# A fused attention and mixture-of-experts layer: another order of work in ten blocks

### Which function is being tuned?

```python
# attention (linear, causal, 16 heads of 8)
q, k, v = silu(x @ Wq), silu(x @ Wk), x @ Wv
q, k = rotary(q), rotary(k)                     # [t*cos, t*sin]
out = ((q @ k.T) * causal_mask) @ v @ Wo
out = out * sigmoid(x @ G1 @ G2)
x = layernorm(x + layernorm(out) * gamma + beta)
# feed-forward: shared expert + 2 of 8 routed experts, 1280 slots each
logits = rms_norm(x) @ router_w.T
top-2 of softmax(logits), weights normalised; slot = running count per expert
routed = sum over experts of w * ((silu(xg @ rg) * (xg @ ru)) @ rd)
shared = (silu(x @ sg) * (x @ su)) @ sd
x = layernorm(x + shared + routed)
```

### Which lines change?

On TensorE the logits move behind the second visit's states, each of three pairs is split so that another product stands between gate and up, the projections come one place earlier or later, and the positions stand ahead of pair 6. VectorE and ScalarE lists follow; VectorE takes the logits, the two best and the choices ahead of the first hidden product. GpSimd's dispatches 1 to 3 and 4 to 7, which were sent in two bursts, each get a wait of their own. Two waits follow from the new order of PSUM bank 1.

```diff
@@ GpSimd
                 if 3 <= b < DIRECT + 2:
+                    q = shared_turn(b)
                     need(gp, pe_av, 4 * b + 1)
                     dispatch(b - 1, (0,))
                     need(gp, pe_S, NS * b + 4)
-                    dispatch(b - 1, (1, 2, 3))
+                    dispatch(b - 1, (1,))
+                    need(gp, pe_av, 4 * b + 2)
+                    dispatch(b - 1, (2,))
+                    need(gp, pe_S, NS * b + 6)
+                    dispatch(b - 1, (3,))
+                    need(gp, pe_gt, 8 * q + 4)
+                    dispatch(b - 1, (4,))
                     first_rstd(b)
-                    need(gp, pe_S, NS * b + 6)
-                    dispatch(b - 1, (4, 5, 6, 7))
+                    need(gp, pe_av, 4 * b + 3)
+                    dispatch(b - 1, (5,))
+                    need(gp, pe_kt, 2 * f + 2)
+                    dispatch(b - 1, (6,))
+                    need(gp, pe_gt, 8 * q + 7)
+                    dispatch(b - 1, (7,))
@@ ScalarE
                     copy_out(b, 0, par)
-                    if b == 2:
-                        silu(f, fp, 1)
                     shared_silu(b, 0)
+                    silu(f, fp, 1)
                     hidden_hi(b, 0)
-                    if b > 2:
-                        silu(f, fp, 1)
                     shared_silu(b, 1)
+                    second_choice(b, par)
+                    copy_out(b, 1, par)
                     hidden_hi(b, 1)
-                    copy_out(b, 1, par)
                     shared_silu(b, 2)
+                    silu(f, fp, 2)
                     hidden_hi(b, 2)
-                    silu(f, fp, 2)
+                    silu(f, fp, 3)
                     shared_silu(b, 3)
-                    silu(f, fp, 3)
+                    values(f, fp, 0)
                     shared_silu(b, 4)
                     hidden_hi(b, 3)
-                    values(f, fp, 0)
                     hidden_hi(b, 4)
-                    values(f, fp, 1)
                     copy_out(b, 2, par)
                     shared_silu(b, 5)
+                    values(f, fp, 1)
+                    hidden_hi(b, 5)
                     keys_by_token()
-                    hidden_hi(b, 5)
                     shared_silu(b, 6)
-                    second_choice(b, par)
                     shared_silu(b, 7)
@@ VectorE
+                    turn(f, fp, 0)
+                    copy_logits(b)
+                    two_best(b)
+                    choices(b, par)
                     shared_hidden(b, 0)
                     mask(b, par, 1)
                     mask_state(b, 3)
                     hidden_lo(b, 0)
+                    gate_norm(b)
                     shared_hidden(b, 1)
-                    turn(f, fp, 0)
-                    gate_norm(b)
-                    gate_moments(b)
                     mask_state(b, 4)
+                    turn(f, fp, 1)
                     hidden_lo(b, 1)
-                    copy_logits(b)
                     shared_hidden(b, 2)
                     mask(b, par, 2)
                     mask_state(b, 5)
+                    turn(f, fp, 2)
                     hidden_lo(b, 2)
-                    turn(f, fp, 1)
                     shared_hidden(b, 3)
-                    turn(f, fp, 2)
+                    gate_moments(b)
+                    shared_hidden(b, 4)
                     turn(f, fp, 3)
-                    shared_hidden(b, 4)
-                    two_best(b)
-                    choices(b, par)
+                    mask_state(b, 6)
                     centre(b)
-                    add_input(b)
-                    mask_state(b, 6)
                     shared_hidden(b, 5)
                     mask(b, par, 3)
+                    add_input(b)
+                    shared_hidden(b, 6)
                     second_moments(b)
-                    shared_hidden(b, 6)
                     mean_square(b)
@@ TensorE, waits of project(f, 1) and of logits
-                    if f - 1 > DIRECT + 2:
+                    if shared_turn(f - 1) is not None:
+                        need(pe, v_lg, f - 2)
+                    elif f - 1 > DIRECT + 2:
                         need(pe, a_kt, 2 * f)
...
-                need(pe, a_silu, 4 * last(b + 1) + 2)
+                need(pe, a_silu, 4 * last(b + 1) + (0 if shared_turn(b) is not None else 2))
@@ TensorE, order (b > 2; for b == 2 the same from logits on)
                         project(f, 0)
                         states_and_out(1)
-                        shared_pair(0)
-                        energies_and_state(1)
-                        project(f, 1)
-                        shared_pair(1)
-                        project_out(b)
                     logits(b)
+                    shared_gate(0)
+                    project(f, 1)
+                    shared_up(0)
+                    energies_and_state(1)
+                    project_out(b)
+                    shared_pair(1)
                     states_and_out(2)
-                    shared_pair(2)
+                    shared_gate(2)
+                    project(f, 2)
+                    shared_up(2)
                     energies_and_state(2)
-                    project(f, 2)
+                    project(f, 3)
                     shared_pair(3)
-                    project(f, 3)
+                    values_projected(0)
                     shared_pair(4)
-                    values_projected(0)
+                    states_and_out(3)
+                    shared_gate(5)
                     values_projected(1)
-                    states_and_out(3)
-                    shared_pair(5)
+                    shared_up(5)
                     energies_and_state(3)
                     keys_turned()
+                    positions(b)
                     shared_pair(6)
-                    positions(b)
                     shared_pair(7)
```

More of the change, by code:

```diff
@@ L2015, in with_feed_forward @@
                         states_and_out(1)
[L2016 to L2020, removed]
-                    logits(b)
+                    logits(b)
+                    shared_gate(0)
[4 more added lines that the diff above has]
+                    shared_pair(1)
                     states_and_out(2)
-                    shared_pair(2)
+                    shared_gate(2)
+                    project(f, 2)
+                    shared_up(2)
                     energies_and_state(2)
-                    project(f, 2)
+                    project(f, 3)
                     shared_pair(3)
-                    project(f, 3)
+                    values_projected(0)
                     shared_pair(4)
-                    values_projected(0)
+                    states_and_out(3)
+                    shared_gate(5)
                     values_projected(1)
-                    states_and_out(3)
-                    shared_pair(5)
+                    shared_up(5)
                     energies_and_state(3)
                     keys_turned()
+                    positions(b)
                     shared_pair(6)
-                    positions(b)
                     shared_pair(7)
```

### What did one profiled run look like?

The page is one execution under the profiler, slowest core; times in us unless marked ns, Lnnn a source line. Parts: engine busy times, 40 slices in busy tenths (PEclk is TensorE's granted clock), DMA queues, the critical chain, the costliest instruction groups (busy, mean ns, idle before and its releaser), DMA issues.

```text
span 841.4 us, 30572 instructions
## 1 busy us (share of the span) xinstructions
PE 783.8 (93%) x12522; PEld 641.0 (76%) x12522; DVE 601.1 (71%) x1946; ACT 353.1 (42%) x742; POOL 403.7 (48%) x375
## 2 busy tenths in 40 slices
PE   5879999999999999999998989997999999999894
PEld 3657777777777777777776767787999999999783
DVE  6577898989889897988988878944444454543674
ACT  6334453545545354454524331323323333323584
POOL 6442243432424334142435454672687878876332
PEclk9999999999999999999999999999999999999997
DMA  5136111212111121111122221214444445433455
GB/s 147 43 107 220 43 45 46 49 34 50 54 44 46 44 53 36 44 54 45 42 71 55 56 49 31 64 52 146 86 64 64 98 95 101 70 51 42 126 147 138
DMA packets 74106, 60.07 MB, mean 71 GB/s; under 512 B 10163, under 2 KB 63722, under 8 KB 73968
## 3 DMA queue, kind: packets, MB, share of 16 engines
q1 hardware_dynamic: 56944, 41.84, 17.7%
q0 software_dynamic: 17024, 16.28, 10.9%
HBM read 23.99 MB, written 28.89 MB: 63 GB/s over the span
## 4 chain that ended last, share of the span: by engine, by line
PE 71%; DVE 15%; issue 8%; DMA 3%; POOL 2%; ACT 1%; DVEq 0%; POOLq 0%; ACTq 0%; SPq 0%
PE bank L1743 6%; PE bank L1745 5%; PE bank L1744 5%; PE energy_and_gate_banks L1743 4%; PE energy_banks L1818 4%; PE bank L2294 4%; PE energy_and_gate_banks L2294 4%; PE energy_and_gate_banks L1843 4%; PE energy_and_gate_banks L1745 3%; PE energy_and_gate_banks L1744 3%; PE energy_banks L1743 3%; PE energy_banks L1745 3%; PE energy_banks L1744 3%; PE bank L1863 2%; PE bank L1777 2%
## 5 line engine op out<-in xcount | busy, mean ns | idle before, releaser
L584 POOL DMA_INDIRECT dispatched_rows<-x,slot x128 | 131.9, 1031 | 174.2 <-PE energy_banks L1818 105.2
L695 POOL DMA_INDIRECT summed_rows<-VP,goal_i x80 | 123.9, 1549 | 43.0 <-issue 22.6
L1030 ACT ACTIVATE sq<-energy_banks 128x512 f32<-128x512 f32 (+1 forms) x96 | 50.6, 527 | 120.0 <-PE energy_banks L1745 118.4
L1178 DVE TENSOR_TENSOR sf<-sf,bank 128x512 f32<-128x512 f32 x88 | 60.3, 686 | 34.9 <-PE bank L1745 33.8
L659 POOL TENSOR_TENSOR rr<-vq,minus_half 128x8 f32<-128x8 f32 x16 | 26.7, 1669 | 104.9 <-DVE vq L1248 104.9
L767 ACT ACTIVATE hidden_rounded<-sf 128x512 fp32r<-128x512 f32 x88 | 55.5, 631 | 41.9 <-DVE sf L1178 41.9
L757 ACT ACTIVATE sf<-energy_and_gate_banks 128x512 f32<-128x512 f32 x88 | 52.7, 599 | 41.6 <-PE energy_and_gate_banks L1745 38.8
L1818 PE MATMUL energy_banks<-EM,VP 64*32 64x64 f32 x4096 | 60.0, 226 | 3.8 <-issue 3.5
L1148 DVE TENSOR_TENSOR EM<-energy_and_gate_banks,causal 128x512 f32<-128x512 f32 x64 | 44.0, 687 | 22.1 <-PE energy_banks L1843 20.1
L730 ACT ACTIVATE sq<-bank 128x512 f32<-128x512 f32 x64 | 38.3, 598 | 41.0 <-PE bank L1745 38.5
L1818 PEld LDWEIGHTS energy_banks<-EM,VP 64*32 64x32 f32 x4096 | 47.7, 105 | 7.8 <-issue 7.2
(11 more groups left out here) (246 smaller groups left out, 2238.4 us busy)
## 6 DMA issues: line engine op xcount, KB each, us to landing
QM<-QT SPq DMA_DIRECT2D x248, 32.0 KB
dispatched_rows<-empty POOLq DMA_DIRECT2D x8, 655.0 KB, 6.6
QM<-dispatched_rows SPq DMA_DIRECT2D x8, 655.0 KB, 5.6
xin<-in_x SPq DMA_DIRECT2D x16, 256.0 KB, 2.8
QM<-summed_rows SPq DMA_DIRECT2D x16, 256.0 KB, 2.9
out_x<-QM SPq DMA_DIRECT2D x16, 256.0 KB, 3.3
summed_rows<-empty SPq DMA_DIRECT2D x13, 256.0 KB, 2.0
dispatched_rows<-x,slot POOLq DMA_INDIRECT x128
```

The source lines that it names most:

```text
L584: g.indirect_dma_start(out=xg_d, out_offset=bass.IndirectOffsetOnAxis(ap=slot[:, n % 2, j:j + 1], axis=0), in_=x1[:, n % 2, j % NC, :], in ...
L695: g.indirect_dma_start(out=sum_d, out_offset=bass.IndirectOffsetOnAxis(ap=goal_i[:, par, t:t + 1], axis=0), in_=ye[:, par, t, :], in_offse ...
L1178: v.tensor_tensor(sf[:, n % SF], sf[:, n % SF], UB[:], ALU.mult).then_inc(v_h, 1)
```

### How fast was the old version?

| | |
|---|---|
| median of 3 runs | 855.93 us (849.79 to 857.34) |
| profiled execution, its own time | 843.22 us |
| its span | 841.4 us |
| TensorE busy | 783.8 us, 93% |
| TensorE weight loads | 641.0 us, 76% |
| VectorE busy | 601.1 us, 71% |
| ScalarE busy | 353.1 us, 42% |
| GpSimd busy | 403.7 us, 48% |
| chain that ended last | PE 71%, DVE 15%, issue 8%, DMA 3% |

### What did the forecast say?

TensorE was taken to bound the ten feed-forward blocks (35.73 of 36.50 us). Ten blocks at 0.2 to 0.4 us, say 3 us off 855.93, gave 853.0 us, range 846 to 860.

### Did it help?

The kernel now needs 0.65% more time.

| | before | after |
|---|---|---|
| median | 850.78 us (842.53 to 857.34, 42 runs) | 855.35 us (850.63 to 862.24, 42 runs) |
| ratio | | 1.0065, 95% interval 1.0049 to 1.0082 |
| profiled execution, its own time | 843.22 us | 857.92 us |
| span | 841.4 us | 856.2 us |
| TensorE busy | 783.8 us, 93% | 787.9 us, 92% |

The changed kernel is 0.65% slower, 4.2 to 7.0 us. The two traces are 14.8 us apart: the one before lies near the fast end of its kernel's executions, so a difference of the spans must first be split by stages. The first rows to read are TensorE's waits over the feed-forward blocks (57 to 440 us), changed kernel first: who was waited for, microseconds in all, times, longest.

A forecast was written before the change was run, and what follows sets the result against it.

The forecast's parts named there:

- TensorE sets the pace: Feed-forward blocks: 35.73 us of TensorE in a block of 36.50 us; at most 0.77 us a block to win.
- VectorE's early idle: VectorE's 1.77 us idle ahead of hidden product 0, claimed to take the 2 us of choices with no new wait.
- the logits' copy: Project 1 newly waits for this copy; claimed to hide behind gate 0, no cost given.
- The rival that it named: Eighth dispatch, behind gate 6, holds turn_x1 1 us more a block: 866 us; slower by over 1% had chance 0.12.
- the chain to turn_x1: Block's end, add_input to scale_x1: turn_x1's 0.42 us wait gets no shorter, so it was left out of the sum.
- gate 7 and up 7: TensorE's waits after pair 6, 0.15 + 0.26 = 0.41 us; the new order should give back 0.2 to 0.4 us.
- Sending the dispatches singly: GpSimd's dispatches, off TensorE's path: claimed to give nothing.

### Why was the prediction wrong?

Terms first. A block is one of the ten steps with the shared expert. Hidden product k is VectorE's product of gate k and up k. add_input and second_moments finish the sum of a sequence's rows and take its moments; mean_square, the power on GpSimd and scale_x1 norm the rows with them; turn_x1 is TensorE's transpose of the result, in the next block. read_positions reads the experts' running positions out of a PSUM bank.

The prediction said 853.0 us against 855.93 us, 3 us faster, range 846 to 860. The time, 855.35 us, lies in the range, but against the kernel before as it was measured with it (850.78 us) the change is a loss of 0.65%, 4.2 to 7.0 us.

**What it had right.** TensorE sets the pace in the ten feed-forward blocks, and no product goes away. The choices fit into VectorE's early idle: in the changed kernel TensorE runs without a gap from 288 to 314 us, most of one block, with two_best and the choices done ahead of the first hidden product and the logits' copy hidden behind gate 0. The rival that it named, an eighth dispatch that lands too late for scale_x1, did not come: VectorE has no idle in front of scale_x1, and with the dispatches sent in their old bursts the kernel took 856.38 us, no less.

**The step that failed.** The prediction looked at the chain to turn_x1 (add_input, second_moments, mean_square, the power on GpSimd, scale_x1), found that it "gets no shorter", and left it, at a cost of nothing. The chain came later: mean_square ends 3.2 us after the start of pair 6's last product instead of 1.8 us in the block that was read, and turn_x1 starts 7.53 us after it instead of 6.60 us. add_input moved behind mask 3 and second_moments behind hidden product 6, and hidden product 6 waits for the up product of pair 6. So 2.2 us of VectorE's work (second_moments, mean_square and read_positions, 313.29 to 315.50 us) stand behind hidden product 6 and ahead of hidden product 7, where it was 0.8 us before (308.44 to 309.20 us). TensorE has only pair 7 and sixteen short products of the next block, from 312.57 to 314.75 us, to cover it. Every other release at the end of the list slipped with it: the reading of the positions, which frees the bank for the next block's first state product, hidden product 7, which the next down product needs, and scale_x1, which turn_x1 needs. The prediction checked only the last of the three.

**The main cause.** Those two moves in VectorE's list. With add_input and second_moments alone put back ahead of hidden products 5 and 6, the changed kernel takes 843.71 us instead of 855.35 us, and a block 35.88 us instead of 36.87 us. With the same two moves made alone in the kernel before, it is 1.0% slower (0.3 to 1.7%), and a block takes 37.34 us instead of 36.57 us. With the moves TensorE waits 1.1 us a block for the positions to be read, in the new order and in the old one; without them it doesn't wait for them at all. The two moves were not tried one by one. The Trainium skill, in "PSUM — Partial Sum Buffer", section "Engine vs sequencer instructions", says that VectorE's queue is strict FIFO and matmuls keep program order; this trace agrees: the positions lay ready at 311 us and were read at 315.40 us, because the end of mask 3, add_input, hidden product 6, second_moments and mean_square stood ahead of them.

**The visible wait was not the price.** With the positions read right behind mask 3, the 1.09 us wait vanished and only 0.32 us a block came back: 0.48 us went to the down product and turn_x1's wait grew from 0.17 to 0.47 us. The kernel took 849.8 us, 5.5 us less, where ten waits of 1.09 us would have made 10.9 us. With read_positions alone moved behind hidden product 7 in the kernel before, a wait of 0.89 us lengthened the block by 0.43 us. The waits for the positions, for hidden product 7 and for scale_x1 shared one cause, late work on VectorE, and each covered the next.

**The gain was mis-sized too, and sat elsewhere.** The prediction looked for 0.2 to 0.4 us a block at gate 7 and up 7. Gate 7 still starts 0.39 us after the last product of pair 6 (0.38 us before): it waits for ScalarE, which takes gate 6 at 311.92 us for 0.60 us, and not for the positions. Up 7 starts 0.86 us after gate 7 instead of 0.95 us, right behind hidden product 6, which ends at 313.38 us. Yet the rest of the change, without the two moves, is worth more: 36.57 - 35.88 = 0.69 us a block, 6.2 us in nine, against a measured 0.33 to 0.97%, that is 2.8 to 8.3 us of 851 us. Of this, 0.30 us sit ahead of gate 6. Before, gate 6 started 0.34 to 0.71 us after the start of the last transpose of the keys in the nine blocks, and 0.05 to 0.06 us after VectorE had read gate 6's bank (mask 3). One block of the kernel before, transposes, mask 3 and gate 6, whose weights waited 0.35 us for mask 3:

```profile
304.78 1.09 PE L1950 MATMUL bank<-ident,KT 128*128 128x128 f32 x8
305.24 0.69 DVE L1148 TENSOR_TENSOR EM<-energy_and_gate_banks,causal 128x512 f32<-128x512 f32 x1
305.98 0.50 PE L1743 MATMUL energy_and_gate_banks<-xgT_hi,ws_hi 128*128 128x512 f32 x1
```

In the changed kernel, and in the one with the two moves put back, the positions stand in that place and follow the last transpose after 0.11 us. So the idea, positions ahead of pair 6, was right, but the wait that it filled was not the one the prediction had read. The other 0.4 us are spread over the block and were not taken apart. Sending the dispatches singly, which was to give nothing, is part of the gain as far as one trace can tell: with the bursts put back in the changed kernel, a block is 0.27 us longer.

**What is left open.** Ten blocks at 0.30 us explain 3.0 of the 4.2 to 7.0 us. Two other kernels differ from the changed one by about 2 us more than their blocks do, too: 11.6 us against 9.9 us with the two pieces put back, 5.5 us against 3.2 us with the positions read early. The mean granted clock of 44 executions of the changed kernel is 0.980, that of 25 of the kernel before 0.982; on 851 us that difference is about 1.7 us (an estimate: the mean clock lost, 0.002, times the time). Whether the change makes the clock fall more often, and where, was not settled.

### What carries over to other kernels?

When an order is changed on an engine that is itself not the bottleneck, list what it releases at the end of the block, each with the instruction that waits for it, and ask how much of its work now stands behind the last input that the bottleneck delivers. Work that needs nothing from the late products (here the moments of a row) belongs ahead of them. And a wait that appears ten times is a place to look, not a price: take the cause away, not the wait, before counting it.

### What did the runs show of the hardware?

- GpSimd's bias add of the next input comes at the end of a block, where VectorE is busy. In the changed kernel it takes 1.66 us and lies over scale_x1 (317.13 to 318.79 us): one of the four instructions of scale_x1 takes 1,314 ns where the least is 336 ns, and the group about 2.08 us instead of 1.11 us. In the kernel before the add takes 1.45 us and lay over a hidden_lo at 310.97 us, which took 1.78 us instead of 0.68 us. So a slip on VectorE of a microsecond chose which of them paid, and here it was the one that TensorE waits for. The Trainium skill, "SBUF — State Buffer", section "Who interferes with whom", states that the two engines share a port pair held as an exclusive lock, and counts operations with two SBUF inputs, as hidden_lo has, and tensor_scalar in a two-port mode among those that contend; the rows agree in that both slow groups lie over GpSimd's add. Whether scale_x1 ran in such a mode no row shows. And lying over the add is not enough: with read_positions behind hidden product 7 in the kernel before, the add took 1.26 us (from 314.85 us), and two hidden_lo that started at 315.41 us took 1.26 us together, no longer than such a pair elsewhere (1.28 us).
- TensorE's granted clock differs from trace to trace at one place of the code. In the changed kernel it was 0.50 (1.2 of 2.4 GHz) from 80 to 82 us, after TensorE had stood idle for 1.90 us ahead of 77.5 us with nothing in the profile to wait for; in the kernel before, TensorE was idle 1.35 us at the same place and the clock stayed at 1.00. In the blocks behind the ten, with the same code, the two traces differ by 8.6 us, with a granted clock of 0.93, 1.00 and 0.94 in three blocks before and 0.88, 0.89 and 0.94 after. That is more than the whole measured effect, so a single pair of traces of this kernel could not have sized it.
